# Causal scores from 32-row products, a head of a graph each, in place of a block-diagonal product

## What was changed

Queries and keys are written by head, with the 32 channels of four graphs side by side, so that after the transposes a head has graph `b` on partitions `32 b` to `32 b + 31`; two transposes of keys take the place of the four of before. One copy on VectorE takes the keys to SBUF; `kbd`, its clearing and its copies go. A score step serves two graphs: a mask matmul into each of two banks (`a0` and `t2`), then for each head one matmul of 32 rows per graph, alternating between the banks. `t2` is shared with stage T, with a wait for the routing. In TensorE's lists the two score steps of a group stand where those of graphs 0 and 2 stood; the other steps keep their order.

```diff
-        qc, qs, qk = sb("qc", [L, GB, QK]), sb("qs", [L, GB, QK]), sb("qk", [L, GB, QK])
-        qT = sb("qT", [C, GB, L])
-        kbd = sb("kbd", [C, GB, NH, L])
+        qc, qs, qk = sb("qc", [L, GB, QK]), sb("qs", [L, GB, QK]), sb("qk", [L, NH + NKV, GB * HD])
+        qT, kT = sb("qT", [GB * HD, NH, L]), sb("kT", [GB * HD, NKV, L])
...
+        score_p = [a0, t2]
...
-            pool.memset(kbd[:], 0.0).then_inc(S["ready"], 1)
...
-                    act.activation(qT[:].rearrange("c b l -> c (b l)"), a0[:], ACT.Copy).then_inc(S["qT"], 1)
-                    act.wait_ge(S["kT_ps"], a + 1)
-                    act.activation(kbd[3 * HD:C, :, 3, :], a1[HD:2 * HD, :].rearrange("c (b l) -> c b l", b=GB), ACT.Copy).then_inc(S["kp"], 1)
-
-                def kh_():
-                    act.wait_ge(S["kd"], 2 * a + 1)
-                    act.activation(kbd[2 * HD:3 * HD, :, 2, :], a1[0:HD, :].rearrange("c (b l) -> c b l", b=GB), ACT.Copy).then_inc(S["kp"], 1)
...
-                        last = act.activation(p2[j % 2][:, h, :], a0[:, h * L:(h + 1) * L], ACT.Exp, bias=nm2[:, j, h:h + 1],
+                        last = act.activation(p2[j % 2][:, h, :], score_p[j % 2][:, h * L:(h + 1) * L], ACT.Exp, bias=nm2[:, j, h:h + 1],
...
-                    dve.tensor_tensor(qk[:], qc[:], qs[:], ALU.add).then_inc(S["qk"], 1)
+                    dve.tensor_tensor(qk[:].rearrange("p h (b d) -> p b h d", b=GB), qc[:].rearrange("p b (h d) -> p b h d", d=HD),
+                                      qs[:].rearrange("p b (h d) -> p b h d", d=HD), ALU.add).then_inc(S["qk"], 1)
...
-                    dve.tensor_copy(kbd[0:HD, :, 0, :], a1[0:HD, :].rearrange("c (b l) -> c b l", b=GB)).then_inc(S["kd"], 1)
-
-                def kh_():
-                    dve.wait_ge(S["kp"], 2 * a + 1)
-                    dve.tensor_copy(kbd[HD:2 * HD, :, 1, :], a1[HD:2 * HD, :].rearrange("c (b l) -> c b l", b=GB)).then_inc(S["kd"], 1)
...
-                    dve.tensor_reduce(nm2[:, j, :], a0[:].rearrange("p (h l) -> p h l", h=NH), AX.X, ALU.max,
+                    dve.tensor_reduce(nm2[:, j, :], score_p[j % 2][:].rearrange("p (h l) -> p h l", h=NH), AX.X, ALU.max,
...
+                    assert n_route[0] == BANK_AT
...
                     flip(a0, qk).then_inc(S["qT_ps"], 1)
-                    for j in range(GB):
-                        last = pe.transpose(a1[0:NKV * HD, j * L:(j + 1) * L], qk[:, j, NH * HD:QK], ident[:])
+                    for i in range(NKV):
+                        last = pe.transpose(a1[:, i * L:(i + 1) * L], qk[:, NH + i, :], ident[:])
                     last.then_inc(S["kT_ps"], 1)
...
-                def score2(j):
-                    if j == 0:
+                def score2(i):
+
+                    if i == 0:
+                        pe.wait_ge(S["kT"], a + 1)
                         pe.wait_ge(S["qT"], a + 1)
-                        pe.wait_ge(S["kd"], 2 * a + 2)
-                        pe.wait_ge(S["kp"], 2 * a + 2)
+                        if late(a, 1):
+                            pe.wait_ge(S["route"], ROUTE * (a - 1) + BANK_AT)
                     else:
-                        pe.wait_ge(S["e2"], 4 * a + j)
-                    pe.matmul(a0[:].rearrange("p (h l) -> p h l", h=NH), identb[:],
-                              causal[:].unsqueeze(1).broadcast_to([L, NH, L]), start=True, stop=False)
-                    pe.matmul(a0[:], qT[:, j, :], kbd[:, j].rearrange("c h l -> c (h l)"), start=False, stop=True).then_inc(S["s_ps"], 1)
+                        pe.wait_ge(S["e2"], 4 * a + 2)
+                    for ps in score_p:
+                        pe.matmul(ps[:].rearrange("p (h l) -> p h l", h=NH), identb[:],
+                                  causal[:].unsqueeze(1).broadcast_to([L, NH, L]), start=True, stop=False)
+                    for h in range(NH):
+                        for q, ps in enumerate(score_p):
+                            of_graph = slice((2 * i + q) * HD, (2 * i + q + 1) * HD)
+                            last = pe.matmul(ps[:, h * L:(h + 1) * L], qT[of_graph, h, :], kT[of_graph, h % NKV, :],
+                                             start=False, stop=h == NH - 1)
+                            if h == NH - 1:
+                                last.then_inc(S["s_ps"], 1)
```

In ORDER, TensorE's list:

```diff
-        E.x.2 G.v1.0 G.p1.2 E.u.2 E.d.0 G.o1.1 A.k E.t.1 G.v1.1 E.x.3 G.p1.3 E.u.3 E.d.1 G.o1.2 A.s2.0 E.x.4 E.t.2 G.v1.2 E.u.4 E.d.2 A.s2.1 E.t.3 E.x.5 A.o2.0 G.o1.3 E.u.5 A.s2.2 G.v1.3 A.v2.0 E.x.6 E.d.3 A.o2.1 G.ot E.t.4 A.s2.3 A.v2.1
+        E.x.2 G.v1.0 G.p1.2 E.u.2 E.d.0 G.o1.1 A.k E.t.1 G.v1.1 E.x.3 G.p1.3 E.u.3 E.d.1 G.o1.2 A.s2.0 E.x.4 E.t.2 G.v1.2 E.u.4 E.d.2 E.t.3 E.x.5 A.o2.0 G.o1.3 E.u.5 A.s2.1 G.v1.3 A.v2.0 E.x.6 E.d.3 A.o2.1 G.ot E.t.4 A.v2.1
```

More of the change, by code:

```diff
@@ L52 @@
 RW = 32
-E8_AT, OHB_AT = 12, 14
+E8_AT, OHB_AT, BANK_AT = 12, 14, 28
 FILLING = {
     "pe": """
[L61 to L64, removed]
+        F.x.7 T.yT F.t.6 F.u.7 G.h F.d.6 T.wo F.t.7 E.x.0 A.hN T.f F.d.7 E.u.0 T.lg E.x.1 T.lt E.u.1 E.t.0 G.st A.q G.p1.0 T.rank E.d.0 A.k E.x.2
+        E.u.2 G.p1.1 G.p1.2 G.o1.0 E.x.3 E.t.1 E.u.3 A.s2.0 E.d.1 G.v1.0 G.p1.3 G.o1.1 E.t.2 E.x.4 A.o2.0 G.v1.1 E.u.4 E.d.2 G.o1.2 E.x.5 E.t.3
+        A.v2.0 G.v1.2 E.u.5 G.o1.3 A.s2.1 G.v1.3 A.o2.1 E.d.3 E.x.6 G.ot A.v2.1 A.o2.2 E.u.6 E.t.4 E.d.4 A.v2.2 E.t.5 A.o2.3 E.d.5 A.v2.3""".split(),
@@ L65 @@
     "act": """
-        F.x.7 F.u.7 F.t.6 G.h E.x.0 F.t.7 T.f E.u.0 T.wo T.lt A.hN E.x.1 T.lg A.v G.st E.u.1 T.rank E.t.0 E.x.2 A.kk E.u.2 G.p1.0 E.x.3
-        A.kh G.o1.0 E.t.1 G.p1.1 E.u.3 G.v1.0 A.s2.0 E.x.4 E.t.2 G.o1.1 G.p1.2 A.o2.0 G.v1.1 E.u.4 G.p1.3 G.o1.2 E.x.5 A.s2.1 G.v1.2 E.u.5
-        E.t.3 G.o1.3 A.v2.0 G.v1.3 A.o2.1 A.s2.2 E.x.6 A.v2.1 A.o2.2 E.u.6 A.s2.3 E.t.4 A.v2.2 E.t.5 A.o2.3 A.v2.3""".split(),
+        F.x.7 F.u.7 F.t.6 G.h E.x.0 F.t.7 T.f E.u.0 T.wo T.lt A.hN E.x.1 T.lg A.v G.st E.u.1 T.rank E.t.0 E.x.2 A.kk E.u.2 G.p1.0 E.x.3 G.o1.0 E.t.1
@@ L69 @@
+        G.p1.1 E.u.3 G.v1.0 A.s2.0 E.x.4 E.t.2 G.o1.1 G.p1.2 A.o2.0 G.v1.1 E.u.4 G.p1.3 G.o1.2 E.x.5 A.s2.1 G.v1.2 E.u.5 E.t.3 G.o1.3 A.v2.0 G.v1.3
+        A.o2.1 A.s2.2 E.x.6 A.v2.1 A.o2.2 E.u.6 A.s2.3 E.t.4 A.v2.2 E.t.5 A.o2.3 A.v2.3""".split(),
     "dve": """
-        T.yT F.u.7 F.g.7 F.d.6 T.wo G.sp N.nx A.z E.u.0 F.d.7 E.g.0 T.lg A.q E.u.1 G.c.0 E.d.0 T.rank E.g.1 G.p1.0 A.kk G.c.1 E.u.2 A.kh
-        E.g.2 G.p1.1 G.c.2 A.s2.0 E.u.3 E.d.1 G.p1.2 E.g.3 G.c.3 G.p1.3 E.u.4 E.d.2 A.s2.1 E.g.4 T.tab A.s2.2 E.u.5 G.ot A.s2.3 E.g.5 E.d.3
@@ L72 @@
-        M.na E.u.6 E.g.6 A.rb E.d.4 E.d.5""".split(),
+        T.yT F.u.7 F.g.7 F.d.6 T.wo G.sp N.nx A.z E.u.0 F.d.7 E.g.0 T.lg A.q E.u.1 G.c.0 E.d.0 T.rank E.g.1 G.p1.0 A.kk G.c.1 E.u.2 E.g.2 G.p1.1
+        G.c.2 A.s2.0 E.u.3 E.d.1 G.p1.2 E.g.3 G.c.3 G.p1.3 E.u.4 E.d.2 A.s2.1 E.g.4 T.tab A.s2.2 E.u.5 G.ot A.s2.3 E.g.5 E.d.3 M.na E.u.6 E.g.6 A.rb
+        E.d.4 E.d.5""".split(),
     "pool": """
@@ L80 @@
     "pe": """
[L81 to L84, removed]
+        T.yT F.x.7 G.h T.wo F.u.7 F.t.6 G.st T.f G.p1.0 F.d.6 E.x.0 A.hN T.lg T.lt E.u.0 G.p1.1 G.o1.0 F.t.7 T.rank A.q F.d.7 E.x.1 E.u.1 E.t.0
@@ L85 @@
+        E.x.2 G.v1.0 G.p1.2 E.u.2 E.d.0 G.o1.1 A.k E.t.1 G.v1.1 E.x.3 G.p1.3 E.u.3 E.d.1 G.o1.2 A.s2.0 E.x.4 E.t.2 G.v1.2 E.u.4 E.d.2 E.t.3 E.x.5
+        A.o2.0 G.o1.3 E.u.5 A.s2.1 G.v1.3 A.v2.0 E.x.6 E.d.3 A.o2.1 G.ot E.t.4 A.v2.1 E.u.6 A.o2.2 E.d.4 A.v2.2 E.t.5 A.o2.3 E.d.5 A.v2.3""".split(),
     "act": """
-        F.x.7 G.h F.u.7 G.st F.t.6 T.f T.wo T.lt E.x.0 G.p1.0 T.lg A.hN G.o1.0 E.u.0 F.t.7 A.v E.x.1 E.u.1 E.t.0 E.x.2 G.p1.1 G.v1.0 E.u.2
-        G.o1.1 A.kk E.t.1 E.x.3 G.v1.1 G.p1.2 A.kh E.u.3 G.o1.2 E.x.4 E.t.2 A.s2.0 E.u.4 G.p1.3 G.v1.2 E.x.5 A.s2.1 E.u.5 G.o1.3 A.o2.0
@@ L88 @@
-        E.t.3 G.v1.3 A.v2.0 T.rank A.s2.2 A.o2.1 E.x.6 E.t.4 A.v2.1 A.s2.3 A.o2.2 A.v2.2 E.t.5 E.u.6 A.o2.3 A.v2.3""".split(),
+        F.x.7 G.h F.u.7 G.st F.t.6 T.f T.wo T.lt E.x.0 G.p1.0 T.lg A.hN G.o1.0 E.u.0 F.t.7 A.v E.x.1 E.u.1 E.t.0 E.x.2 G.p1.1 G.v1.0 E.u.2 G.o1.1
+        A.kk E.t.1 E.x.3 G.v1.1 G.p1.2 E.u.3 G.o1.2 E.x.4 E.t.2 A.s2.0 E.u.4 G.p1.3 G.v1.2 E.x.5 A.s2.1 E.u.5 G.o1.3 A.o2.0 E.t.3 G.v1.3 A.v2.0
+        T.rank A.s2.2 A.o2.1 E.x.6 E.t.4 A.v2.1 A.s2.3 A.o2.2 A.v2.2 E.t.5 E.u.6 A.o2.3 A.v2.3""".split(),
@@ L89 @@
     "dve": """
-        T.yT N.nx T.wo G.sp F.u.7 A.z F.g.7 G.c.0 F.d.6 G.p1.0 T.lg T.rank E.u.0 G.c.1 E.g.0 G.p1.1 F.d.7 E.u.1 E.g.1 A.q E.d.0 G.c.2 E.u.2
-        G.p1.2 E.g.2 A.kk A.kh G.c.3 E.d.1 E.u.3 E.g.3 A.s2.0 G.p1.3 E.d.2 E.u.4 E.g.4 A.s2.1 T.tab E.u.5 A.s2.2 E.d.3 G.ot E.g.5 A.s2.3
-        M.na E.d.4 A.rb E.u.6 E.g.6 E.d.5""".split(),
+        T.yT N.nx T.wo G.sp F.u.7 A.z F.g.7 G.c.0 F.d.6 G.p1.0 T.lg T.rank E.u.0 G.c.1 E.g.0 G.p1.1 F.d.7 E.u.1 E.g.1 A.q E.d.0 G.c.2 E.u.2 G.p1.2
+        E.g.2 A.kk G.c.3 E.d.1 E.u.3 E.g.3 A.s2.0 G.p1.3 E.d.2 E.u.4 E.g.4 A.s2.1 T.tab E.u.5 A.s2.2 E.d.3 G.ot E.g.5 A.s2.3 M.na E.d.4 A.rb E.u.6
@@ L93 @@
+        E.g.6 E.d.5""".split(),
     "pool": """
@@ L100 @@
     "pe": """
```

(43 more changed lines are left out.)

## The computation

```python
q = (h @ wq.T).reshape(Bx, Tx, NH, HD).transpose(0, 2, 1, 3)      # NH = 4, HD = 32
k = (h @ wk.T).reshape(Bx, Tx, NKV, HD).transpose(0, 2, 1, 3)     # NKV = 2
...
q = q * cos + _rotate_half(q) * sin
k = k * cos + _rotate_half(k) * sin
k = jnp.repeat(k, NREP, axis=1)
scores = jnp.einsum('bhtd,bhsd->bhts', q, k) / jnp.sqrt(jnp.float32(HD))
scores = jnp.where(causal[None, None], scores, jnp.float32(-1e+30))
att = jax.nn.softmax(scores, axis=-1)
y = jnp.einsum('bhts,bhsd->bhtd', att, v)
```

## Where the time went without the edit

| | before |
|---|---|
| median of 3 runs | 1671.25 us (1670.6 to 1672.6) |
| profiled execution: span | 1674.6 us |
| TensorE matmuls (PE) | 1438.9 us, 86% |
| TensorE weight loads (PEld) | 994.0 us, 59% |
| VectorE (DVE) | 1250.5 us, 75% |
| ScalarE (ACT) | 1151.5 us, 69% |
| GpSimd (POOL) | 931.7 us, 56% |
| PE in the chain that ended last | 35% |

### Profiler output for the unedited kernel

How to read it: one execution, slowest core, us unless ns; L and a number is a source line. 1 busy time by engine, 2 the same in 40 slices (tenths; PEclk the granted TensorE clock), 3 DMA queues, 4 the chain that set the end, 5 groups by cost and what they waited for, 6 DMA issues and landing times.

```text
span 1674.6 us, 38798 instructions
## 1 busy us (share of the span) xinstructions
PE 1438.9 (86%) x9942; PEld 994.0 (59%) x9942; DVE 1250.5 (75%) x4207; ACT 1151.5 (69%) x4422; POOL 931.7 (56%) x849
## 2 busy tenths in 40 slices
PE   5666888999999999999999999999999998775765
PEld 3434556666666666666666666666666665454543
DVE  4667778888878888888888888888888887545232
ACT  4676667777777778877777777777778775542322
POOL 2133546666666566666666666666666665445333
PEclk9989999999999999999999999999999999998887
DMA  6011212232322222322323322223223232122221
GB/s 177 16 40 46 42 30 58 58 60 56 60 52 56 56 55 57 58 42 55 60 58 59 59 57 59 54 54 58 57 56 59 41 60 44 25 37 44 28 35 18
DMA packets 158737, 87.58 MB, mean 52 GB/s; under 512 B 32661, under 2 KB 154173, under 8 KB 158269
## 3 DMA queue, kind: packets, MB, share of 16 engines
q0 software_dynamic: 46208, 34.51, 14.3%
q1 hardware_dynamic: 111357, 50.40, 11.9%
q10 hardware_dynamic: 960, 0.20, 0.1%
HBM read 41.65 MB, written 43.40 MB: 51 GB/s over the span
## 4 chain that ended last, share of the span: by engine, by line
PE 35%; DVE 15%; issue 9%; DMA 6%; POOL 4%; ACT 2%; SPq 1%; POOLq 0%; DVEq 0%; ACTq 0%
PE bank L1172 5%; DMA out<-ys,xt 5%; PE bank L1151 5%; PE bank L985 5%; PE bank L1155 4%; PE bank L1076 3%; PE bank L1165 3%; POOL routed L456 2%; PE bank L1095 2%; DVE hg L942 2%; PE bank L1138 1%; DVE ub L787 1%; PE bank L1101 1%; PE bank L1017 1%; DMA xt<-routed 1%
## 5 line engine op out<-in xcount | busy, mean ns | idle before, releaser
L472 POOL DMA_INDIRECT out<-ys,xt x264 | 420.3, 1592 | 436.1 <-DMA out<-ys,xt 214.1
L456 POOL DMA_INDIRECT routed<-fx,slot x256 | 262.0, 1023 | 173.0 <-issue 73.3
L1151 PE MATMUL bank<-w_s,xT 128*128 x528 | 221.2, 502 | 48.9 <-ACT xT L632 28.3
L1172 PE MATMUL bank<-w_s,hsT 128*128 (+1 forms) x1584 | 234.2, 285 | 19.6 <-ACT hsT L639 19.6
L1172 PEld LDWEIGHTS bank<-w_s,hsT 128*128 128x128 f32 (+1 forms) x1584 | 213.2, 196 | 58.3 <-issue 43.1
L942 DVE SCALAR_TENSOR_TENSOR hg<-sg,bank 128x341 f32<-128x341 f32 x264 | 133.7, 506 | 106.9 <-ACT sg L626 105.6
L575 ACT ACTIVATE p<-ub,nm 128x128 f32<-128x128 f32 x512 | 199.1, 399 | 14.4 <-DVE nm L792 14.4
L1155 PE MATMUL bank<-w_s,xT 128*128 x528 | 201.6, 464 | 0.9 <-DVE hu L950 0.9
L626 ACT ACTIVATE sg<-bank,xt 128x341 f32<-128x341 f32 x264 | 144.5, 547 | 78.7 <-PE bank L1151 78.0
L586 ACT ACTIVATE p<-bank,nm 128x128 f32<-128x128 f32 x512 | 180.8, 367 | 10.6 <-DVE nm L798 7.1
L638 ACT ACTIVATE hsT<-bank 128x256 f32<-128x256 f32 x264 | 103.2, 391 | 99.4 <-PE bank L1165 97.0
(11 more groups left out here) (182 smaller groups left out, 3136.4 us busy)
## 6 DMA issues: line engine op xcount, KB each, us to landing
xt<-routed SPq DMA_DIRECT2D x264, 65.5 KB, 1.9
xT_in<-in_xt SPq DMA_DIRECT2D x32, 256.0 KB
xs<-in_x SPq DMA_DIRECT2D x32, 256.0 KB, 3.4
out<-bs SPq DMA_DIRECT2D x32, 256.0 KB, 2.3
out<-ys,xt POOLq DMA_INDIRECT x264
routed<-fx,slot POOLq DMA_INDIRECT x256, 2.4
w_s<-in_w SPq DMA_DIRECT2D x2, 1364.0 KB
adj<-in_adj SPq DMA_DIRECT2D x32, 64.0 KB
```

Of the source, the lines that this page charges most:

```text
L456: pool.indirect_dma_start(routed, bass.IndirectOffsetOnAxis(slot[p][:, i:i + 1], 0), fx[i // GB][p][:, i % GB, :], None).then_inc(S[f"sc{p ...
L472: pool.indirect_dma_start(out_rows, bass.IndirectOffsetOnAxis(xt[r][:, C:C + 1].bitcast(I32), 0), ys[r][:], None, compute_op=ALU.add, **bo ...
L1151: pe.matmul(h1_p[:, 0:HID], xT[q][:], w1_s[:, bass.ds(e, 1), :].rearrange("c a n -> c (a n)"), start=True, stop=True).then_inc(S["h1"], 1)
L1172: last = pe.matmul(y_p[:, 0:C], hsT[r % 2][0:n, c, :], w2_s[0:n, bass.ds(e, 1), c, :].rearrange("p a c -> p (a c)"), start=c == 0, stop=c ...
```

## Measured

The edit cost 2.2% of the run time.

The changed kernel takes 1710.36 us (median of 4, 1710.2 to 1711.8) against 1671.92 us of the kernel before on the same chip: 1.0222 times as long, 95% interval 1.0195 to 1.0249. The forecast was 1628 us and faster. The kernels of the experiments ran later, on two chips, where the kernel before took 1682.38 and 1684.61 us (medians of 7); each is given as a ratio to it. The times in us that were expected of them were set beside the 1671.92 us of the first comparison, so some 10 to 13 us of each measured time come from that.

A forecast was written before the change was run, and what follows sets the result against it. TensorE was taken as the bound: 1.5 us a group from scores plus 0.3 from transposes, 1.8 us, makes 58 us over 32 groups; three quarters, 43 us, gives 1628 us. Range 1600 to 1668 us.

The forecast's parts named there:

- what TensorE is spared should mostly come out of the time: Mid kernel: TensorE, busy 187.93 of 200 us, bounds the kernel, so its spared work, 1.8 us a group, mostly shortens the time.
- The sum's terms: Per group of four graphs: 1.5 us saved in score products and 0.3 us in key transposes, together 1.8 us.
- The forecast for the products of a pair: Score steps: 16 instructions of 128 columns, overlapping two by two at 0.08 us each, 1.3 us a pair against 2.04 before.
- The saving: Score products on TensorE: 1.5 us less a group, from old products at 1.02 us a graph.
- The key transposes: Two of four fall away in each group, at 0.15 us each: 0.3 us saved.
- The period itself: Mid kernel: a group of four graphs takes about 46.2 us, from 13 groups in 600 us.
- The strongest way to the slower side: Row tiles don't overlap: 2.56 us a pair, at most 1695 us, about 1685 with copies spared; slower given 0.13.
- The score steps lose one bank round trip per pair.: Score steps: one bank round trip fewer for each pair of graphs; no size given.
- The wait for the bank shared with the routing: Score steps: this new wait lies behind work that ended long before; no size given.
- Copies spared thin the waits.: Key copies: ScalarE spared 1.2 us a group, VectorE about 1 us; neither bounds, but TensorE's remaining waits thin.
- merely less bound: Start and drain are less bound by TensorE; with the kept step order, a reason to take three quarters of 58 us.

## Looking back

### Why the prediction was wrong

**The main cause, half of the loss.** The new score step serves two graphs and holds TensorE 1.62 us where a step of one graph held it 1.08, and what ScalarE and VectorE wait for stands behind it. The period of a group in mid kernel went from 45.14 to 45.82 us, 16.4 of the 34.0 us. Pairing with the old products, in steps of 2.15 us, gave 47.08 us; the pair step without its masks, 1.10 us long, gave 45.25. The period goes up and down with the length of the step, and not with what the score steps of a group take of TensorE in sum: 4.3 us in the kernel before, 4.3 with the old products paired, 3.2 in the changed kernel and 2.2 without masks.

**The step that failed: "what TensorE is spared should mostly come out of the time".** It was inferred from a busy share of 94%. An instruction of 128 columns is shown as some 0.28 us long and yet takes 0.05 to 0.16 us of TensorE's time, so busy time also covers latency, and short waits vanish in it. After the change TensorE was busy 181.4 instead of 187.9 of 200 us, VectorE and ScalarE were less busy as well, and every group took longer. Without the masks the score steps held TensorE half as long as in the kernel before, and a group still took 0.1 us more than there. The bound was the chain from engine to engine, in which each list is run strictly in order.

**The sum's terms were near, and worth nothing.** The forecast for the products of a pair was 1.3 us for 16 instructions; they took 1.1. The two graphs did overlap: 0.073 us an instruction, against 0.144 with one graph a step on 32 rows. This agrees with the Trainium skill, TensorEngine Tiling (Array Packing), Theoretical Speedup, which allows up to four times for 32 rows; only two tiles were used here. The saving was smaller than forecast all the same, 1.1 us a group in the score steps (4 of 1.08 us to 2 of 1.62) instead of 1.5: an old product held TensorE 0.86 us (739.13 to 739.99), not the 1.02 of its busy time, and the masks, which the sum left out, take 0.2 us a group more ahead of 32-row products. The key transposes fell from 7.8 to 5.0 us for 13 groups, 0.2 us a group instead of 0.3. The period itself was read as about 46.2 us, from 13 groups in 600 us; it was 45.14. The strongest way to the slower side was put down to tiles that don't overlap; the slower time came with tiles that do.

**"The score steps lose one bank round trip per pair."** They do, but that round trip was only in part a loss before. About half of the dropped step's 1.08 us lay where TensorE had to wait for VectorE's `ys` anyway; now 0.54 us of that place is idle. Meanwhile graph 0 gets its scores only with graph 1's, and VectorE waits 0.58 us for them. The wait for the bank shared with the routing never held TensorE up in mid kernel, as forecast.

**"Copies spared thin the waits."** ScalarE and VectorE became less busy, but their work ends late: ScalarE waits 1.19 us instead of 0.55 behind the first pair step and then runs all but gapless for 8.0 us. From 400 to 1300 us its waits for the transposes of the experts' input grew from 29.1 to 44.6 us.

**Not foreseen: a collision grew.** VectorE's subtraction ahead of the routing ends when GpSimd's addition ends. It took 0.49 us on average before and 0.72 after, 0.23 us a group and so at most a third of the 0.68; how much of it reaches the period is not shown. The Trainium skill, GPSIMD Engine Reference, Specifications, says that GpSimd shares its SBUF interfaces with VectorE and contends with instructions that read two SBUF inputs; the subtraction reads two, and the trace agrees. It may be part of why the period is not a clean function of the step: without masks it rose to 0.81 us.

**The start, the other half, was taken as merely less bound, and its cause stays open.** Group 7 began 17.4 us later, of which some 6 is what the unchanged kernel itself varied (305.7 and 312.2 us in two traces). TensorE stood at 1.2 GHz for 99 us of the first 300, against 38 and 51 in the two traces of the kernel before. All kernels with a changed score step had 78 to 120 us of it. The work taken from TensorE does not explain it: with the old products only paired, no work was taken and there were 78 us; with one graph a step on 32 rows TensorE was busier than before and there were 120; the old load put back inside the steps of the first groups left 85 us and cost 17.6 us more; put back in the gaps it left 82 us and won 1 us. Whether the lower clock slows the start, or a start with longer waits between bursts lowers the clock, these runs don't settle. A version with the old steps in the first groups and the new ones behind was not tried.

### What to carry to other kernels

A high busy share of TensorE doesn't prove that it is the bound: look whether the others wait for it at the place of the change, and for how long it is held there. Before steps are merged, ask who waits behind the longer one, and whether the dropped one stood in a wait that stays: here 3.2 us of score work in two pieces cost more than 4.3 us in four. Where every engine runs a fixed list, what a change of step lengths is worth in another order of steps can't be read from the old one; a new order was not tried here.

### What the runs showed of the hardware

- Two f32 products of 32 rows on different rows and banks overlap: 0.073 us an instruction of 128 columns (30.6/420), against 0.144 on the same rows (60.0/416).
- Going from masks over all rows to 32-row products costs a little: two masks then hold TensorE 0.53 us (715.90 to 716.43) against 0.44 ahead of full products (727.77 to 728.21), and one 0.30 (725.72 to 726.02) against 0.22. The Trainium skill, TensorEngine Tiling (Array Packing), Key Properties, says that a change of the tiling mode drains the engine; 0.08 to 0.09 us is what the trace has for it.
- A subtraction of 128x32 elements on VectorE, 0.19 us when alone, took up to 1.1 us beside an addition of 128x512 on GpSimd, and ended 0.05 us behind it.
- The same program began group 7 at 305.7 and 312.2 us, with 38 and 51 us of the first 300 at 1.2 GHz, while its period in mid kernel agreed within 0.03 us.
